# One query for two heads, two tiles scored side by side, and the maxima moved to the end of VectorE's step

**Trace summary.** How to read it: one execution, slowest core, us unless ns; L and a number is a source line. 1 busy time by engine, 2 the same in 40 slices (tenths; PEclk the granted TensorE clock), 3 DMA queues, 4 the chain that set the end, 5 groups by cost and what they waited for, 6 DMA issues and landing times. The chain is left out here.

```text
span 2671.0 us, 37522 instructions
## 1 busy us (share of the span) xinstructions
PE 2568.6 (96%) x13403; PEld 1313.6 (49%) x13403; DVE 2096.3 (78%) x3205; ACT 1702.3 (64%) x3108; POOL 1412.1 (53%) x382
## 2 busy tenths in 40 slices
PE   7999999999999999999999999999899999998876
PEld 4555555455455555545554545545434444444444
DVE  7988898888889889898888989987374546457447
ACT  6777777777777777777777777776201144344556
POOL 6777777677777777777776767666410100000100
PEclk9999999999999999999999999999899999999988
DMA  4000000000000000000000000000100000000000
GB/s 111 11 11 13 9 9 10 12 9 9 13 9 9 13 9 9 13 9 13 9 13 13 9 13 9 13 9 1 28 1 1 1 1 5 1 5 5 5 5 13
DMA packets 106636, 30.48 MB, mean 11 GB/s; under 512 B 96150, under 2 KB 97238, under 8 KB 106454
## 3 DMA queue, kind: packets, MB, share of 16 engines
q1 hardware_dynamic: 106454, 28.08, 5.1%
HBM read 25.70 MB, written 2.36 MB: 11 GB/s over the span
## 5 line engine op out<-in xcount | busy, mean ns | idle before, releaser
L663 POOL TENSOR_SCALAR st_floor_l<-st_tiles 128x1024 bf16<-128x1024 f32 x288 | 1305.7, 4534 | 522.4 <-DVE st_tiles L427 522.4
L551 ACT ACTIVATE turned<-st_turn 128x512 f32<-128x512 f32 x1152 | 625.0, 598 | 423.4 <-PE st_turn L325 423.3
L427 DVE TENSOR_TENSOR st_tiles<-st_S,graph 128x1024 f32<-128x1024 f32 x576 | 702.9, 1220 | 164.9 <-PE st_S L316 162.9
L544 ACT ACTIVATE st_tiles<-st_tiles,st_neg_max 128x1024 f32<-128x1024 f32 x576 | 666.3, 1157 | 10.7 <-DVE st_neg_max L440 10.4
L325 PEld LDWEIGHTS st_turn<-ident,st_tiles 128*128 128x128 f32 x4608 | 493.3, 141 | 257.2 <-issue 129.6
L325 PE MATMUL st_turn<-ident,st_tiles 128*128 128x128 f32 x4608 | 578.9, 278 | 5.7 <-ACT st_tiles L544 4.6
L316 PE MATMUL st_S<-st_x_t,st_q 64*128 64x512 f32 x2048 | 510.1, 615 | 2.0 <-ACT st_q L557 1.2
L348 PE MATMUL st_mix<-turned,x_cur 128*64 128x512 f32 x2048 | 495.9, 605 | 0.0
L440 DVE CUSTOM_DVE_ANT_0 st_tiles<-st_tiles,st_floor_e 128x1024 f32<-128x1024 f32 x288 | 352.5, 1224 | 7.6
L440 DVE CUSTOM_DVE_ANT_0 st_tiles<-st_tiles,st_floor_l 128x1024 f32<-128x1024 f32 x288 | 350.9, 1218 | 0.0
L348 PEld LDWEIGHTS st_mix<-turned,x_cur 128*64 128x64 f32 x2048 | 124.1, 136 | 329.9 <-issue 286.4
(11 more groups left out here) (172 smaller groups left out, 2171.1 us busy)
## 6 DMA issues: line engine op xcount, KB each, us to landing
st_scale<-st_scratch SPq DMA_DIRECT2D x128, 128.0 KB, 3.3
graph<-in_adj SPq DMA_DIRECT2D x8, 512.0 KB, 8.5
x_cur<-in_x SPq DMA_DIRECT2D x8, 256.0 KB, 4.7
out<-x_cur SPq DMA_DIRECT2D x8, 256.0 KB, 2.6
la_w<-in_L_gnn_weight SPq DMA_DIRECT2D x6, 256.0 KB, 4.3
st_scratch<-st_row_inv SPq DMA_DIRECT2D x64, 4.0 KB
st_head_w<-in_L_gnn_Wh SPq DMA_DIRECT2D x2, 256.0 KB, 3.8
st_out_w<-in_L_gnn_W_out SPq DMA_DIRECT2D x1, 256.0 KB, 10.8
```

The lines of the kernel that those rows point to most:

```text
L427: dve.tensor_tensor(tiles[:, t % RING, :], S[:, slot, :], k["graph"][:, i, :], ALU.mult).then_inc(taken[slot], 1)
L544: act.activation(tiles[:, t % RING, :], tiles[:, t % RING, :], ACT.Exp, bias=neg_max[:, u % 4, i:i + 1], scale=-1.0, accum_out=row_sum[:, ...
L551: act.activation(weights_t[:, u % 2, g * TPH:(g + 1) * TPH, at(0, i, P)], bank.rearrange("p (t n) -> p t n", t=TPH), ACT.Copy).then_inc(fr ...
L663: pool.tensor_scalar(floor_l[:, p % 2, :], tiles[:, late(p) % RING, :], 0.0, NEG_HEADS, ALU.is_equal, ALU.mult).then_inc(floor_l_in, 1)
```

**Timings so far.**

| what | value |
| --- | --- |
| time, median of three runs | 2673.74 us (2664.89 to 2675.52) |
| profiled execution: time, span | 2672.79 us, 2671.0 us |
| whole span: TensorE, VectorE, ScalarE, GpSimd busy | 96%, 78%, 64%, 53% |
| 600 to 1200 us, of 600 us: TensorE, VectorE, ScalarE, GpSimd busy | 600.00, 536.68, 456.40, 433.05 us |
| starts of scoring, five steps running | 1025.49, 1032.93, 1038.65, 1044.37, 1050.95 us |
| TensorE's scoring of the two tiles of a step | 1.99 us |
| first product of VectorE after a score's start, where it waited | 1.17 to 1.18 us |
| granted clock of TensorE, 60 to 1800 us | 1.00 |

**Reference program.**

```python
def gat_layer(x, graph, W, b):
    h = x @ W
    s = einsum('bnd,bmd->bnm', h, h) * graph
    s = where(s == 0.0, -1e16, s)
    a = softmax(s, axis=2)
    return einsum('bnm,bmd->bnd', a, h) + b
heads = vmap(lambda W, b: gat_layer(flow_x, graph, W, b))(Wh, bh)   # 8 heads, 64 -> 128 features
x = leaky_relu(concatenate(heads))
out = leaky_relu(gat_layer(x, graph, W_out, b_out))                # 1024 -> 64 features
```

**Change tried.** For every second head TensorE multiplies the grams of two heads at once, and `q` then holds one head in each half of the partitions. `x_t` holds all nodes in both halves, so a step scores two tiles in turn, each from its own half of the partitions, by halves of the columns; the tiles of a step are now j and j + 4. An output unit copies its doubled features to `x_t` and takes `sums` as its other operand. On VectorE both maxima come after the two products, the floor and the additions of the heads.

```diff
     def tile_of(t):
         p = t // 2
-        return p // STEPS_IN, 2 * (p % STEPS_IN) + (1 - t % 2)
+        return p // STEPS_IN, p % STEPS_IN + TPH * half_of(p // STEPS_IN, t % 2)
...
-        if j == 1 and kind(u + 1):
+        if j == 1 and (kind(u + 1) == OUTPUT or kind(u + 1) == HEAD and units[u + 1][2] % 2 == 0):
             return "query", u + 1
...
-        x_t = sb("x_t", [P, 2, HALF])
+        x_t = sb("x_t", [P, 2, N])
...
-        q = sb("q", [P, 2, N])
+        q = sb("q", [P, 2, 2, HALF])
...
                 if kind(u) == HEAD:
...
+                    for half in range(2):
+                        rows = slice(half * C, (half + 1) * C)
+                        bank, full = bank_for("query", u, half)
+                        pe.matmul(bank, gram[rows, units[u][2] // 2].rearrange("p a c -> p (a c)"),
+                                  x_t[rows, batch(u) % 2, at(0, half, HALF)], start=True, stop=True).then_inc(full, 1)
...
             def turn_x(u):
                 pe.wait_ge(paired_in, batch(u) + 1)
-                bank, full = bank_for("x_t", u, 0)
-                for t in range(TPH):
-                    last = pe.transpose(bank[:, at(0, t, P)], paired[:, t].rearrange("p a c -> p (a c)"), k["ident"][:, :])
-                last.then_inc(full, 1)
+                for half in range(2):
+                    bank, full = bank_for("x_t", u, half)
+                    for t in range(TPH):
+                        last = pe.transpose(bank[:, at(0, t, P)], paired[:, half * TPH + t].rearrange("p a c -> p (a c)"),
+                                            k["ident"][:, :])
+                    last.then_inc(full, 1)
...
-            def score(t):
...
-                wait_count(pe, taken[slot], n)
-                for half in range(2):
-                    rows = slice(half * C, (half + 1) * C)
-                    last = pe.matmul(S[:, slot, at(0, half, HALF)], q[rows, u % 2, at(0, i, P)], xs[rows, :],
-                                     start=True, stop=True)
-                last.then_inc(scored[slot], 1)
+            def score(p):
...
+                for side in range(2):
+                    wait_count(pe, taken[side], p)
+                for half in range(2):
+                    for side in range(2):
+                        rows = slice(side * C, (side + 1) * C)
+                        own = (q[rows, duo(u) % 2, half_of(u, side), at(0, j, P)] if kind(u) == HEAD
+                               else sums[rows, batch(u) % 4, at(0, j, P)])
+                        last = pe.matmul(S[:, side, at(0, half, HALF)], own, x_t[rows, batch(u) % 2, at(0, half, HALF)],
+                                         start=True, stop=True)
+                        if half:
+                            last.then_inc(scored[side], 1)
...
                 if p + 1 < TOTAL:
-                    score(late(p + 1))
-                    score(early(p + 1))
+                    score(p + 1)
...
                 if p < TOTAL:
                     product(late(p))
+                if p < TOTAL:
+                    product(early(p))
+                    flooring(p)
+                if j == 3 and kind(u - 2) == OUTPUT:
+                    take_output(u - 2)
+                if j == 3 and kind(u - 2) == HEAD:
+                    add_heads(u - 2)
                 if 1 <= p <= TOTAL:
                     maximum(late(p - 1))
-                if p < TOTAL:
-                    product(early(p))
-                if j == 3 and kind(u - 2) == OUTPUT:
-                    take_output(u - 2)
-                if p < TOTAL:
-                    flooring(p)
-                if j == 3 and kind(u - 2) == HEAD:
-                    add_heads(u - 2)
                 if p < TOTAL:
                     maximum(early(p))
```

More of the change, by code:

```diff
@@ L33 @@
 HALF = N // 2
+QUARTER = N // 4
 PAIRS = B // 2
@@ L135, in late, with half_of, duo @@
         return 2 * p + 1
+    def half_of(u, side):
+        return side ^ (units[u][2] % 2 if kind(u) == HEAD else 0)
+    def duo(u):
+        return heads_before[u] // 2
     def tile_of(t):
         p = t // 2
-        return p // STEPS_IN, 2 * (p % STEPS_IN) + (1 - t % 2)
+        return p // STEPS_IN, p % STEPS_IN + TPH * half_of(p // STEPS_IN, t % 2)
     turn_uses, turn_places = [0, 0, 0], {}
@@ L171, in mix_part @@
         return (u, j) if kind(u) else (None, None)
-    take_banks(("x_t", 0), 1)
+    take_banks(("x_t", 0), 2)
     take_banks(("query", 0), 2)
@@ L184, in attention_stream @@
         if name:
-            take_banks((name, u), 1 if name in ("x_t", "values") else 2)
+            take_banks((name, u), 1 if name == "values" else 2)
     with ExitStack() as local:
@@ L198, in attention_stream @@
         head_w, out_w = sb("head_w", [P, HEADS, HID]), sb("out_w", [P, HEADS, C])
-        gram, head_b = sb("gram", [P, HEADS, P]), sb("head_b", [P, HEADS])
+        gram, head_b = sb("gram", [P, HEADS // 2, 2, C]), sb("head_b", [P, HEADS])
         bias = sb("bias", [P, C])
-        x_t = sb("x_t", [P, 2, HALF])
+        x_t = sb("x_t", [P, 2, N])
         sums = sb("sums", [P, 4, HALF])
-        q = sb("q", [P, 2, N])
+        q = sb("q", [P, 2, 2, HALF])
         tiles = sb("tiles", [P, RING, N])
@@ L212, in attention_stream @@
         y = sb("y", [P, NT, C])
-        paired = sb("paired", [P, TPH, 2, C])
+        paired = sb("paired", [P, NT, 2, C])
         scratch = nc.dram_tensor("st_scratch", [2, N], F32, kind="Internal").ap()
@@ L279, in query @@
             def query(u):
-                xs = x_t[:, batch(u) % 2, :] if kind(u) == HEAD else sums[:, batch(u) % 4, :]
                 if kind(u) == HEAD:
-                    wait_taken(pe, "x_t", units.index((HEAD, batch(u), 0)), 0)
-                    pe.wait_ge(grams_in, 2)
+                    for half in range(2):
+                        wait_taken(pe, "x_t", units.index((HEAD, batch(u), 0)), half)
+                    pe.wait_ge(grams_in, 8)
+                    for half in range(2):
[3 more added lines that the diff above has]
+                                  x_t[rows, batch(u) % 2, at(0, half, HALF)], start=True, stop=True).then_inc(full, 1)
                 else:
                     wait_taken(pe, "out", units.index((HEAD, batch(u), HEADS - 1)), 0)
-                for half in range(2):
-                    rows = slice(half * C, (half + 1) * C)
[L288 to L292, removed]
+                    for half in range(2):
+                        bank, full = bank_for("query", u, half)
+                        pe.matmul(bank, k[f"dup{half}"][:, :], sums[:, batch(u) % 4, :], start=True, stop=True).then_inc(full, 1)
             def turn_x(u):
                 pe.wait_ge(paired_in, batch(u) + 1)
-                bank, full = bank_for("x_t", u, 0)
-                for t in range(TPH):
-                    last = pe.transpose(bank[:, at(0, t, P)], paired[:, t].rearrange("p a c -> p (a c)"), k["ident"][:, :])
-                last.then_inc(full, 1)
+                for half in range(2):
+                    bank, full = bank_for("x_t", u, half)
[3 more added lines that the diff above has]
+                    last.then_inc(full, 1)
             def turn_sums(u):
@@ L305, in turn_sums @@
                 last.then_inc(full, 1)
-            def score(t):
-                u, i = tile_of(t)
-                slot, n = t % 2, t // 2
-                xs = x_t[:, batch(u) % 2, :] if kind(u) == HEAD else sums[:, batch(u) % 4, :]
+            def score(p):
+                u, j = p // STEPS_IN, p % STEPS_IN
                 for half in range(2):
-                    wait_taken(pe, "query", u, half)
-                wait_count(pe, taken[slot], n)
+                    wait_taken(pe, "query", u - 1 if kind(u) == HEAD and units[u][2] % 2 and kind(u - 1) == HEAD else
+                               u - 2 if kind(u) == HEAD and units[u][2] % 2 else u, half)
+                for side in range(2):
+                    wait_count(pe, taken[side], p)
                 for half in range(2):
-                    rows = slice(half * C, (half + 1) * C)
-                    last = pe.matmul(S[:, slot, at(0, half, HALF)], q[rows, u % 2, at(0, i, P)], xs[rows, :],
-                                     start=True, stop=True)
-                last.then_inc(scored[slot], 1)
+                    for side in range(2):
[6 more added lines that the diff above has]
+                            last.then_inc(scored[side], 1)
             def turn_tile(t):
@@ L385, in _ @@
                     pe.wait_ge(w_taken, h // 4 + 1)
-                last = pe.matmul(S[:, h // 4, HALF + (h % 4) * P:HALF + (h % 4 + 1) * P], wt[:, h, :], wt[:, h, :],
+                last = pe.matmul(S[:, h // 4, HALF + (h % 4) * C:HALF + (h % 4 + 1) * C], wt[:, h, :], wt[:, h, 0:C],
                                  start=True, stop=True)
@@ L390, in _ @@
             query(0)
-            score(late(0))
-            score(early(0))
+            score(0)
             for p in range(END):
@@ L507, in _ @@
```

(23 more changed lines are left out.)

**Effect.** Slower: a run takes 0.9% more time than it did.

The changed kernel took 2692.43 us (median of five runs, 2691.41 to 2700.55), beside 2665.82 us for the kernel before (median of five, 2664.89 to 2675.52); the ratio over all runs is 1.009, with a 95% interval of 1.0071 to 1.0109. It is slower by about 0.9%. The profiled execution took 2691.55 us, with a span of 2689.8 us.

What follows compares the result with a forecast made beforehand. TensorE was taken to bound the kernel. Waits of 0.3 us in 64 heads, 19 us, made 23 us with the transposes, the saving without queries being given back: 2696 us, range 2648 to 2732.

Steps and rivals of the forecast that it cites:

- That TensorE sets the pace: Where the change acts, TensorE bounds the kernel: busy in all 600 us, while VectorE and ScalarE have gaps.
- the size of the saving: Removing 32 of 64 head queries, each making its step 0.86 us longer, saves 27 us at most.
- That the late tile's scores come later: Late tile's scores, which VectorE takes first, come with the early tile's, about 0.96 us later than before.
- The exponential there: Late tile's exponential on ScalarE can start at 1051.2 instead of 1050.68 us, delaying the output multiply 0.5 to 0.6 us.
- Where TensorE would wait: At each head's output multiply: some 0.3 us with a query; 1.2 us without, giving back the 0.86 us saving.
- The sum: Over the kernel, 64 times 0.3 us is 19 us of loss, with the transposes 23 us: 2696 us.
- the added transposes: Four more transposes for each batch's features, about half a microsecond each time, 4 us in all.
- one chain, from the exponential to the output multiply: ScalarE needs 3.22 us to the head's activation, 1.28 us for it; the output multiply starts 0.31 us after.
- The other side: VectorE starts its step early enough, TensorE stays full, 27 less 4 us are gained: 2650 us; chance of faster 0.27.

**Why the prediction was right, and where one of its steps was wrong.**

**The main cause of the outcome.** The changed kernel is slower because VectorE can't begin its step before both tiles are scored: its late product starts 2.06 us after the scoring starts, where it started at 1.17. That was shown by putting this one wait into the old way of scoring: with every second query left out and VectorE's new order the kernel took 2650.67 us, and with the late product also waiting for the early tile's scores 2694.14 us. The changed kernel took 2692.43.

**That TensorE sets the pace, and the size of the saving: right.** It was busy in all of 600 us before. With every second query left out and nothing else changed, the kernel took 2646.72 us beside 2673.51: 27 us, as forecast from 32 steps of 0.86 us. So the queries were on the path, and the saving was real.

**That the late tile's scores come later: right in kind, a little large in size.** 0.96 us was forecast; 2.06 less 1.17 is 0.89 us. In a plain step ScalarE's late exponential follows by about as much: it starts 6.32 us after the score's start where it started at 5.45, and ScalarE stands idle ahead of it for VectorE's maximum, 0.76 us. In a step with a query's copy the forecast misread its row. It added the 0.96 us to a product that had not waited for scores, but stood behind another operation of VectorE's and started 1.54 us into its step. After the change that product starts 2.31 us in, 0.77 us later, and the late maximum is done 6.52 us in. The exponential there starts 0.66 us later (6.31 and 6.97 us; 0.5 was forecast), but not for the maximum: ScalarE's copies ahead of it wait 1.08 us for transposes that TensorE brings late, since it was itself held up in the query. So this size was met by luck.

**Where TensorE would wait: wrong.** The prediction put the wait at the output multiply of each head, 0.3 us with a query and 1.2 us without, so 0.3 us of loss in every head. In the unit with a query that was read, the output multiply keeps its place, 4.54 us into its step. TensorE loses its time a step earlier: 0.66 us in the middle of the query, whose second half needs a bank of `turn` that ScalarE's copies free 2.34 us into the step instead of 1.46. This wait lets ScalarE catch up before the output multiply. In heads without a query, 0.61 us go at the next unit's mixing, whose only bank VectorE empties at the end of its late step, and 0.37 us in the step behind it, most of it at the multiply by the head's weights. A head with a query thus takes 26.13 us where it took 25.47 (5.72 + 5.72 + 7.24 + 7.45 for 5.72 + 5.72 + 6.58 + 7.45), and one without 25.59 (5.72 + 5.72 + 6.33 + 7.82).

**The sum: near, by luck.** The forecast was 0.3 us of loss in each of 64 heads, 19 us, and 4 us for the added transposes. By the starts of scoring behind the first six steps, the heads' steps lose 17.5 us, 0.27 us a head, and the steps with the added transposes 3.3 us. But 0.27 us is a mean of other parts than the forecast's: 0.66 us in a usual head with a query, 0.12 us in one without, and nothing in the seven queries right behind a step with added transposes, which take 6.58 us as before. Another 7.2 us lie in the stream's start, for which the forecast had no term: scoring begins 2.6 us later, and the first six steps take 4.6 us more. How much of that is the change's stays open, as scoring also began 2.2 us later with VectorE's new order alone. By the times, the loss was 26.6 us beside five runs of the kernel before and 18.9 us beside thirteen others; 23 was forecast. The late layers alone differ by some 9 us between executions of unchanged code (773.6 and 782.9 us), so an agreement of a few microseconds in the total proves nothing about the parts. The forecast followed one chain, from the exponential to the output multiply, and forgot the other users of what ScalarE and VectorE hand back. Which of the waits ends last in each step has to be looked for among all banks.

**The other side.** That the chain keeps up and 2650 us are reached was the strongest rival. Its conditions held with the old scoring: with half the queries and VectorE's new order, 2650.67 us. With the late product also waiting for the early tile's scores, and nothing else changed, the kernel took 2694.14 us: there the chain no longer keeps up.

**What the new order does.** By itself it changes nothing in the kernel's time that the runs resolve (2674.76 us beside 2673.51). In the changed kernel it is needed: with the old order put back the kernel took 2729.14 us. The early product and the addition of the heads then come too late: steps of mixing and turning alone last 5.82 us instead of 5.72, as the slots of the scores come free late, and steps with an output multiply 8.03 us, in which TensorE waits for the bank of that multiply.

The Trainium skill, "Perfetto Trace Analysis", section Matmuls, advises to rotate independent multiplies through different PSUM banks, so that ScalarE's or VectorE's emptying of one overlaps the next multiplies. The traces agree as long as the emptying keeps its phase: three banks in turn showed no wait at the query before, and 0.66 us at each usual one once ScalarE's copies came 0.87 us later.

**What to carry to other kernels.**

Leaving out every second query paid here as long as the scores came one tile after the other: joining the completion of two results cost 43.5 us by one semaphore wait, against 27 us saved in multiplies. So a query that serves two heads has to be had without joining them; no run here tried that. When the bound engine gets less work, look at every buffer that it takes back from the others in that step, since the next wait is found there and not at the one place where the chain looked longest. To price a wait, put it alone into the kernel that lacks it, and compare the lengths of the steps before the totals.

**What the runs showed of the hardware.**

Two multiplies on different halves of the rows end almost together, as the start of VectorE's first product shows: issuing the late tile's first brought it 0.05 us earlier (2.01 instead of 2.06 us), not the quarter of a microsecond by which the multiplies seem to follow each other in the records.

GpSimd's floor got faster by the order of VectorE's operations alone: 4537 ns in the middle before, and 3628 ns with nothing but the new order, with all else the same. The three kernels with the old order show 4536 or 4537 ns, the five with the new one 3628 or 3629. The view by tile of the kernel with nothing but the new order (counts, then shortest, middle and longest in ns):

```profile
L662 POOL TENSOR_SCALAR st_floor_l<-st_tiles x288: 3627/3628/3651, 21.3 to 1854.1; 128x1024 bf16<-128x1024 f32 x144
```

The cause was not tested, and it cost or brought nothing here, since VectorE didn't wait for that floor in either order. The Trainium skill, "SBUF — State Buffer", section SBUF: two separate sides, says that a VectorE operation with two inputs in SBUF and a GpSimd operation that reads SBUF lock each other out for a whole instruction. The records don't show a full block: in the changed kernel GpSimd's floor is recorded from 1028.60 for 3.63 us, and a maximum of VectorE with two inputs in SBUF lies within it, from 1030.29, at its usual 1.22 us (GpSimd's records are rough). That GpSimd's time hangs on what VectorE runs beside it would fit the 0.91 us between the two orders; it is not shown.
